# Down projection and result by tokens instead of by channels in a three-layer attention kernel

**Profiler page.** How to read it: one execution, slowest core, us unless ns; L and a number is a source line. 1 busy time by engine, 2 the same in 40 slices (tenths; PEclk the granted TensorE clock), 3 DMA queues, 4 the chain that set the end, 5 groups by cost and what they waited for, 6 DMA issues and landing times.

```text
span 394.5 us, 5746 instructions; the slowest of 8 cores (386.7 to 394.5 us)
## 1 busy us (share of the span) xinstructions
PE 364.4 (92%) x2237; PEld 302.7 (77%) x2237; DVE 209.8 (53%) x571; ACT 198.5 (50%) x276; POOL 56.3 (14%) x55
## 2 busy tenths in 40 slices
PE   0889998999999999898999999898999999989796
PEld 0779986899899999774699999774699899736542
DVE  2554629674913773778601763677410614946633
ACT  1365635474973637546373646446374875313420
POOL 2020005000500022025300010025000100050031
PEclk9999999999999999999999999999999999999999
DMA  3430011001100000039100000036100000080093
GB/s 87 116 81 2 3 57 51 0 2 59 50 0 2 2 0 2 1 56 215 53 2 1 2 1 2 1 55 163 53 2 2 0 2 1 9 207 28 30 163 105
DMA packets 12267, 16.40 MB, mean 42 GB/s; under 512 B 4112, under 2 KB 5584, under 8 KB 12240
## 3 DMA queue, kind: packets, MB, share of 16 engines
q1 hardware_dynamic: 11264, 15.71, 16.2%
q10 hardware_dynamic: 976, 0.33, 0.4%
HBM read 13.80 MB, written 2.23 MB: 41 GB/s over the span
## 4 chain that ended last, share of the span: by engine, by line
PE 75%; DVE 9%; DMA 4%; ACT 4%; issue 4%; POOL 1%; SPq 1%; DVEq 0%; POOLq 0%
PE total L743 15%; PE total L712 12%; PE slot L639 7%; PE slot L640 7%; PE slot L642 7%; PE slot L699 6%; PE total L802 5%; PE slot L633 3%; PE slot L635 3%; PE slot L634 3%; DMA combine_rows<-combine_scratch 2%; PE slot L683 2%; DMA image<-in_x 2%; DVE negmax L976 2%; SPq L332 1%
## 5 line engine op out<-in xcount | busy, mean ns | idle before, releaser
L976 DVE TENSOR_REDUCE negmax<-slot 128x1 f32<-128x1024 f32 x32 | 39.0, 1220 | 53.1 <-PE slot L642 52.9
L743 PEld LDWEIGHTS total<-x,e 128*128 128x128 f32 x512 | 61.9, 192 | 2.3
L712 PE MATMUL total<-values,e0T 128*128 128x128 f32 x512 | 62.7, 276 | 0.0
L712 PEld LDWEIGHTS total<-values,e0T 128*128 128x128 f32 x512 | 61.1, 192 | 1.6
L743 PE MATMUL total<-x,e 128*128 128x128 f32 x512 | 62.4, 275 | 0.0
L479 ACT ACTIVATE e<-slot,negmax 128x1024 f32<-128x1024 f32 x32 | 35.7, 1115 | 48.7 <-DVE negmax L976 48.4
L492 ACT ACTIVATE e<-slot 128x1024 f32<-128x1024 f32 x32 | 32.6, 1018 | 35.0 <-PE slot L642 35.0
L467 ACT ACTIVATE e0T<-slot 128x1024 f32<-128x1024 f32 x32 | 32.7, 1020 | 10.4 <-PE slot L699 10.1
L699 PE MATMUL slot<-ident,e 128*128 128x128 f32 x256 | 33.5, 274 | 3.4 <-ACT e L479 2.8
L518 ACT ACTIVATE silu<-slot 128x512 f32<-128x512 f32 x32 | 19.1, 596 | 32.7 <-PE slot L635 32.7
L494 ACT ACTIVATE e<-e 128x1024 f32<-128x1024 f32 x32 | 33.9, 1059 | 1.0
(11 more groups left out here) (174 smaller groups left out, 603.2 us busy)
## 6 DMA issues: line engine op xcount, KB each, us to landing
combine_rows<-combine_scratch SPq DMA_DIRECT2D x32, 256.0 KB, 8.2
image<-in_x SPq DMA_DIRECT2D x8, 256.0 KB, 3.3
imageT<-in_x_tokens SPq DMA_DIRECT2D x4, 512.0 KB, 4.9
out<-result SPq DMA_DIRECT2D x8, 256.0 KB, 2.0
hidden<-in_L_ffn_W_gate SPq DMA_DIRECT2D x1, 256.0 KB, 5.8
hidden<-in_L_ffn_W_up SPq DMA_DIRECT2D x1, 256.0 KB, 5.9
routed_down<-in_L_ffn_W_down SPq DMA_DIRECT2D x4, 64.0 KB, 2.0
hidden<-in_L_conv_qkv_w ACTq DMA_DIRECT2D x1, 192.0 KB, 4.8
```

Of the source, the lines that this page charges most:

```text
L712: last = eng.matmul(total[k][:, tile(j)], e0T[:, t % 2, tile(m)], values[:, m, :], start=(m == 0), stop=(m == T - 1))
L743: last = eng.matmul(total[k][:, tile(j)], e1[:, t % RING, tile(i)], x1[n % 2][:, t, :], start=False, stop=(t == T - 1 and j == TK - 1))
L976: eng.tensor_reduce(negmax[:, t:t + 1], whole(slot), AX.X, ALU.max, negate=True).then_inc(max_done, 1)
```

**Timings so far.**

| What | Value |
| --- | --- |
| time, median of 3 runs | 397.22 us (395.19 to 397.82) |
| profiled execution, span of the slowest core | 394.5 us (cores 386.7 to 394.5) |
| PE (TensorE matmul) busy | 364.4 us, 92% |
| PEld (weight load, overlaps PE) busy | 302.7 us, 77% |
| DVE (VectorE) busy | 209.8 us, 53% |
| ACT (ScalarE) busy | 198.5 us, 50% |
| POOL (GpSimd) busy | 56.3 us, 14% |
| chain of waits, by engine | PE 75%, DVE 9%, DMA 4%, ACT 4%, issue 4% |
| granted TensorE clock | 9 tenths or more in all 40 slices |

**Reference program.**

```
x: (32, 128, 32, 32) float32          # 128 channels, 1024 tokens an image
# layer 0, attention on channels
h    = group_norm(x, 32 groups) * w + b
q,k,v = split(qkv_w @ h + qkv_b)
x    = x + proj_w @ (softmax(q^T k / sqrt(128)) applied to v) + proj_b
t    = tokens of x                     # (32, 1024, 128)
# layer 1, cosine attention
y    = layer_norm(t);  yn = y / |y|
t    = t + softmax((yn yn^T)^2) @ y
# layer 1, mixture of experts
z    = layer_norm(t)
shared = (silu(z @ shared_gate) * (z @ shared_up)) @ shared_down      # hidden 64
routed = sum over 8 experts of combine[e] * ((silu(z @ Wg[e]) * (z @ Wu[e])) @ Wd[e])   # top 2
out  = (t + shared + routed), turned back to (32, 128, 32, 32)
```

**Patch.** The down projection swaps its operands: a tile of 128 tokens of `hidden` becomes the stationary side and the down weights the moving side, so a product of 512 columns becomes four of 128 columns, and comes out as tokens. VectorE adds it in place to `tokens2`, which is now two buffers, and the store writes tokens; the host turns the layout. The skip transposes on TensorE, ScalarE's copy of them, the buffers `result` and `zeros`, and the matmuls of zeros are gone: the first product into each `total` bank carries the start flag, and the three others of the bank don't.

```diff
-USES: (1, "skip", n - 2), (2, "skip", LAST - 1), (2, "skip", LAST)
+USES: none of these
...
-        tokens2 = sb("tokens2", [P, T, C])
+        tokens2 = [sb(f"tokens2_{i}", [P, T, C]) for i in range(2)]
-        result = sb("result", [P, 2, N])
...
-                    eng.dma_start(out[n][:, cols(k)], result[:, n % 2, cols(k)]).then_inc(stored, 16)
+                    eng.dma_start(out[n][:, k * TK:(k + 1) * TK, :], tokens2[n % 2][:, k * TK:(k + 1) * TK, :])\
+                       .then_inc(stored, 16)
...
-            def read_skip(n):
-                if n > 1:
-                    eng.wait_ge(stored, 16 * K * (n - 1))
-                slot, before = place(n, "skip")
-                eng.wait_ge(slot_filled[slot], before + 1)
-                copy(result[:, n % 2, :], whole(slot)).then_inc(slot_read[slot], 1)
...
             def experts(n):
-                read_skip(n)
                 shared_gate_silu(n)
...
-                    if t == 0 and j == 0:
-                        eng.matmul(total[k][:, :], zeros[:, 0:P], zeros[:, :], start=True, stop=False)
                     last = eng.matmul(total[k][:, tile(j)], e1[:, t % RING, tile(i)], x1[n % 2][:, t, :],
-                                      start=False, stop=(t == T - 1 and j == TK - 1))
+                                      start=(t == 0 and j == 0), stop=(t == T - 1 and j == TK - 1), skip_group_check=True)
...
-            def turn_skip(n):
-                slot = fill(n, "skip")
-                for t in range(T):
-                    last = eng.transpose(slots[slot][:, t // TK, tile(t % TK)], tokens2[:, t, :], ident[:, :])
-                last.then_inc(slot_filled[slot], 1)
...
-                eng.matmul(total[k][:, :], shared_down[:, :], shared_hidden[:, cols(k)], start=True, stop=False)
+                for j in range(TK):
+                    eng.matmul(total[k][:, tile(j)], shared_hidden[:, tile(k * TK + j)], shared_down[:, :],
+                               start=(j == 0), stop=False, skip_group_check=True)
...
-                    last = eng.matmul(total[k][:, :], routed_down[:, q, :], hidden[:, q, cols(k)],
-                                      start=False, stop=(q == Q - 1))
+                    for j in range(TK):
+                        last = eng.matmul(total[k][:, tile(j)], hidden[:, q, tile(k * TK + j)], routed_down[:, q, :],
+                                          start=False, stop=(q == Q - 1 and j == TK - 1), skip_group_check=True)
...
             def add_context(n, k):
+                    if n > 1:
+                        eng.wait_ge(stored, 16 * K * (n - 1))
...
             def write_result(n, k):
-                skip, skips = place(n, "skip")
-                eng.wait_ge(slot_read[skip], skips + 1)
                 eng.wait_ge(total_filled[k], SUM_PLACE["down", n] + 1)
-                eng.tensor_tensor(result[:, n % 2, cols(k)], total[k][:, :], result[:, n % 2, cols(k)], ALU.add)\
-                   .then_inc(total_read[k], 1)
+                half = tokens2[n % 2][:, k * TK:(k + 1) * TK, :].rearrange("p t c -> p (t c)")
+                eng.tensor_tensor(half, total[k][:, :], half, ALU.add).then_inc(total_read[k], 1)
...
-    result = nc.dram_tensor("out", (BATCH, C, N), F32, kind="ExternalOutput").ap()
+    result = nc.dram_tensor("out", (BATCH, P, T, C), F32, kind="ExternalOutput").ap()
```

More of the change, by code:

```diff
@@ L68 @@
 for n in range(2, BATCH):
-    USES += [*attention_uses(n), (1, "skip", n - 2), (0, "shared", n - 2), *expert_uses(n - 2, 0), (2, "combine", n - 2),
+    USES += [*attention_uses(n), (0, "shared", n - 2), *expert_uses(n - 2, 0), (2, "combine", n - 2),
              (2, "cosine", n - 1), *expert_uses(n - 2, 1)]
@@ L74 @@
          *gram_uses(LAST, 0, 6), (2, "normed2", LAST - 1), *gram_uses(LAST, 6, T), (2, "router", LAST - 1),
-         (2, "skip", LAST - 1), (0, "shared", LAST - 1), *expert_uses(LAST - 1, 0), (2, "combine", LAST - 1),
-         *expert_uses(LAST - 1, 1), (2, "normed2", LAST), (2, "router", LAST), (2, "skip", LAST), (0, "shared", LAST),
+         (0, "shared", LAST - 1), *expert_uses(LAST - 1, 0), (2, "combine", LAST - 1),
+         *expert_uses(LAST - 1, 1), (2, "normed2", LAST), (2, "router", LAST), (0, "shared", LAST),
          *expert_uses(LAST, 0), (2, "combine", LAST), *expert_uses(LAST, 1)]
@@ L102, in build @@
         ident = sb("ident", [P, P])
-        zeros = sb("zeros", [P, CHUNK], F32R)
         group_mean = sb("group_mean", [P, P])
@@ L281, in build @@
         block = ctx.enter_context(nc.Block())
-        CONSTANTS = 9 + EXPERTS
+        CONSTANTS = 8 + EXPERTS
         QUERY_LOADS, BIAS_LOADS, GROUP_LOADS, WEIGHT_LOADS = 3, 2, 2, 6 + Q
@@ L363, in _ @@
             eng.memset(ident[:, :], 0.0).then_inc(constants_set, 1)
-            eng.memset(zeros[:, :].bitcast(F32), 0.0).then_inc(constants_set, 1)
             eng.memset(group_mean[:, :], 1.0 / (GROUP * 2 * K)).then_inc(constants_set, 1)
@@ L370, in _ @@
                 eng.memset(first_wins[:, e:e + 1], float(EXPERTS - e)).then_inc(constants_set, 1)
-            eng.wait_ge(constants_set, 6 + EXPERTS)
+            eng.wait_ge(constants_set, 5 + EXPERTS)
             eng.affine_select(out=ident[:, :], in_=ident[:, :], compare_op=ALU.not_equal, fill=1.0, base=0,
@@ L867, in _ @@
             attention(2)
-            turn_skip(0)
             experts(0)
@@ L878, in _ @@
             attention(3)
-            turn_skip(1)
             experts(1)
@@ L918, in _ @@
             context_tile(3, 5)
-            turn_skip(2)
             context_tile(3, 6)
@@ L934, in _ @@
             route(3)
-            turn_skip(3)
             experts(3)
@@ L999, in add_context @@
                     eng.wait_ge(rrows_done, n + 1)
+                    if n > 1:
+                        eng.wait_ge(stored, 16 * K * (n - 1))
                 for j in range(TK):
                     t = k * TK + j
-                    last = eng.scalar_tensor_tensor(out=tokens2[:, t, :], in0=total[k][:, tile(j)],
+                    last = eng.scalar_tensor_tensor(out=tokens2[n % 2][:, t, :], in0=total[k][:, tile(j)],
                                                     scalar=e1_rrows[:, t:t + 1], in1=tokens[n % 2][:, t, :],
@@ L1222, in ln2_stats_half @@
                 eng.wait_ge(total_read[k], SUM_PLACE["context", n] + 1)
-                stats(k, tokens2, ln2_stats, ln2_step)
+                stats(k, tokens2[n % 2], ln2_stats, ln2_step)
             def ln2_variance(n, *halves):
@@ L1236, in normalise2 @@
                 for k in halves:
-                    normalise(k, normed2, tokens2, ln2_negmean, ln2_rstd, normed2_done)
+                    normalise(k, normed2, tokens2[n % 2], ln2_negmean, ln2_rstd, normed2_done)
             def invert_rows(n):
@@ L1434 @@
     scratch = nc.dram_tensor("combine_scratch", [EXPERTS * T, P], F32).ap()
-    result = nc.dram_tensor("out", (BATCH, C, N), F32, kind="ExternalOutput").ap()
+    result = nc.dram_tensor("out", (BATCH, P, T, C), F32, kind="ExternalOutput").ap()
     build(nc, *args, scratch, result)
     r = run_bass_kernel_spmd(nc, per_core, core_ids=list(range(CORES)))
-    return np.concatenate([r.results[i]["out"] for i in range(CORES)], axis=0).reshape(whole.shape)
+    tokens = np.concatenate([r.results[i]["out"] for i in range(CORES)], axis=0)
+    return np.ascontiguousarray(tokens.transpose(0, 3, 2, 1)).reshape(whole.shape)
```

**Forecast.** The prediction took TensorE to bound the kernel where the change acts; zeros -3.4, skips -3.0 and down projection +0.3 us sum to -6.1 us, so 397.2 becomes 391.1 us, range 388.5 to 394.3.

**Effect.** Change in run time: -0.65%.

The changed kernel takes 393.46 us (median of 8 runs, 392.55 to 395.23) against 396.04 us for the kernel before (8 runs, 395.19 to 397.82): a ratio of 0.9935, 95% interval 0.9912 to 0.9959, or 2.6 us faster. The forecast was 6.1 us faster. Executions in which the cores of one die ran at a lower granted clock are left out of all comparisons here.

A forecast was written before the change was run, and what follows sets the result against it.

The forecast's parts named there:

- faster by over 1%: Whole kernel: time falls by more than 1% against the kernel before; chance 0.76.
- the case given 0.19: Whole kernel: time stays within 1% of the kernel before; chance 0.19.
- TensorE bounds the kernel where the change acts: TensorE: busy 92% of the span, 75% of the chain of waits, so time taken from it counts, with an exception.
- The matmuls of zeros gone: Start of each second attention, in the chain on TensorE: eight records of 3.5 us go, counted as -3.4 us.
- Down projection at the same cost: Down projection, four images: 40 products at 0.88 to 0.96 us become eight records of 0.89 us each; +0.3 us over all.
- Skip transposes and their copy gone: Transposes (0.89 us an image) and ScalarE's copy (1.03 us) go: -0.9, -1.2, -0.9 us and nothing; sum -3.0 us.
- Image 1: Skips of image 1: transposes and copy both in the chain, table load can hide under the shared product; -1.2 us.
- The sum: Whole kernel: -3.4 (zeros) - 3.0 (skips) + 0.3 (down projection) = -6.1 us.
- Image 3, forecast nothing: Skips of image 3: VectorE goes from picks to gated product without idle time, its chain starting from the router's logits; nothing.
- The way to slower: Down projection: 320 records at a load's 0.19 us instead of 0.11, about +25 us, time about 416 us; slower 0.05.

**Why the forecast had the direction and missed the size.**

The change is faster because it takes work off TensorE where TensorE sets the end, and the gain is 2.6 us and not 6.1 because the work that goes was over-priced and the work that comes under-priced: together they are worth about 2.8 us. This is shown by both kernels with TensorE kept busy by unread matmuls in its wait for the gated shared product (`shared_hidden`, which VectorE makes from the SiLU), which holds the clock at or near 1.00: 393.11 us without the change and 390.35 us with it, a difference that the intervals leave between about 1.2 and 4.4 us. The forecast was 391.1 us with a range of 388.5 to 394.3, which holds the measured 393.46 us. That is partly luck: the forecast started from 397.2 us, the median of three runs, and eight runs put the kernel before at 396.04. As a gain the range was 2.9 to 8.7 us, and the measured 2.6 us lies just outside it. The chance of 0.76 for "faster by over 1%" went to a case that did not come, since 0.65% lies in the case given 0.19. The steps:

- **TensorE bounds the kernel where the change acts.** Right for the attention and the down projections: with the clock held, the three long stretches of the first images went from 99.47 to 99.02, from 47.33 to 47.15 and from 73.38 to 72.72 us. Without that the third grew, from 73.38 to 73.86 us, as the clock fell in it.
- **The matmuls of zeros gone, forecast -3.4 us.** Wrong by size: they are worth -1.9 us. The step took the durations of the eight records added up, 3.5 us, as their cost. Durations of matmuls overlap. In the kernel before:

```profile
102.66 0.39 PE L742 MATMUL total<-zeros 128*128 128x512 f32 x1
102.89 1.05 PE L743 MATMUL total<-x,e 128*128 128x128 f32 x8
```

  The next matmul starts 0.23 us after the first, though its row says 0.39. With the zeros alone put back into the changed kernel the stretch with two of the eight was 0.48 us longer, so 0.24 us each. The Trainium skill says in "Perfetto Trace Analysis", section "Identifying the Most-Contended Engine", that the busy time of matmuls is not a good measure of how close a kernel is to the roofline, because they are pipelined. The trace agrees that rows of matmuls overlap, 0.39 us long and 0.23 us apart.
- **Down projection at the same cost, forecast +0.3 us.** Wrong by size: +0.35 us for each of four images, +1.4 us if the last image, whose end waits on transfers as well, is counted in full. From start to start ten products (one image's) take 9.11 us wide and 9.46 us narrow. The step had 8.97 us for the ten wide ones from the chain of waits, and 8.9 us for the narrow ones, ten times the 0.89 us of a short run of that shape in the context. The chain of the changed kernel has 1.98 + 7.34 = 9.32 us for the narrow ones, so they were under-priced: 0.93 us each and not 0.89.
- **Skip transposes and their copy gone, forecast -0.9, -1.2, -0.9 and 0 us for the four images.** Measured from the router's logits to the gated shared product: -0.91, -0.52, -0.87 and 0.00 us. Image 1 failed. ScalarE's table load, which had stood between the copy and the SiLU, did hide under the shared product as foretold, but the step looked only at TensorE and ScalarE. VectorE was idle for 1.69 us ahead of the gated shared product in image 0, and only for 0.56 us in image 1, where its own choice of the experts (the picks) ends later. The timeline of the kernel before, then of the changed one (start us, us, engine, line):

```profile
253.94 1.02 ACT L513 ACTIVATE shared_silu<-slot 64x1024 f32<-64x1024 f32 x1
254.16 0.27 DVE L1111 TENSOR_TENSOR combine<-probs,picked 128x64 f32<-128x64 f32 x1
...
254.99 1.22 DVE L1034 TENSOR_TENSOR shared_hidden<-shared_silu,slot 64x1024 f32<-64x1024 f32 x1 [0.56 <-ACT shared_silu L513]
```

```profile
250.33 1.02 ACT L511 ACTIVATE shared_silu<-slot 64x1024 f32<-64x1024 f32 x1 [0.89 <-PE slot L632]
...
252.37 0.27 DVE L1092 TENSOR_TENSOR combine<-probs,picked 128x64 f32<-128x64 f32 x1
252.68 1.22 DVE L1017 TENSOR_TENSOR shared_hidden<-shared_silu,slot 64x1024 f32<-64x1024 f32 x1
```

  The SiLU ends at 251.35 us now, and VectorE takes it up only at 252.68, straight from the picks, with no idle time: so it gained about its 0.56 us and no more.
- **The sum.** 6.1 less 1.5 (zeros), 1.1 (down) and 0.7 (image 1) is 2.8 us, what the two kernels with filled waits differ by. The agreement is closer than the intervals can show, and in the profiled executions of these two the stretches differ by 4.4 us, of which 0.8 lie in the tail and have no explanation here.
- **Image 3, forecast nothing.** Right for shared_hidden, but the forecast stopped there and missed that TensorE would wait longer. Its wait grew from 2.31 to 3.69 us, the granted clock fell to 0.50 (1.2 GHz) behind it on all eight cores, and the write of the routing weights, which the last transfers wait for, was issued 5.02 us after shared_hidden started. Before it was 3.75 to 3.77 us on seven cores of eight, and in the changed kernel with the wait filled 3.75 to 3.76 us on all. The stretch to the last addition grew from 23.7 to 24.9 us. The same wait doesn't cost the same each time: with the zeros put back it was 3.67 to 3.70 us as well, and the write came after 3.77 to 5.02 us. In the whole time the loss nearly cancels against what the kernel before lost itself: filling the waits took 2.9 us off that one and 3.1 us off the changed one.
- **The way to slower**, small products whose weight loads don't hide, did not come: 64 narrow records take 7.17 us from start to start, 0.11 us each, though each load's row says 0.19.

The Trainium skill, "TensorE: Matmul & The Clock Gate", section "What's actually happening", names two states, 1.2 and 2.4 GHz, and says that activity releases the throttle; the traces agree, with 0.50 after the wait and 1.00 when the wait is filled.

**What to carry to other kernels.**

Price a matmul by the distance between starts, in a run of its own shape and on to the second matmul behind the run, and never by the sum of its rows. When work goes from TensorE ahead of a wait for another engine, work out the new wait: it gives only what that engine itself was idle, and the longer idle time of TensorE can drop the clock just where the critical chain goes on. Try unread matmuls in such a wait; 29 of them took 3.1 us off here. They must end with the wait: in the kernel before, on two cores, they started late and put the write of the routing weights 0.87 us back.

**What the runs showed of the hardware that was not expected.**

- Unread matmuls in the waits took 2.9 us off the kernel before although its page shows a granted clock of 9 tenths or more in all 40 slices: the page's core was the one with a mean of 1.000, and the seven others had 0.987 to 0.999. How much of the 2.9 us is the clock's stays open, as that core was the slowest of its execution without any drop.
- More matmuls made a TensorE-bound kernel faster: 390.35 against 393.46 us, with 29 more of 512 columns.
- Waits much shorter than 3.69 us were followed by a drop: 1.90 us in image 0 of the changed kernel on core 7, whose matmuls went from 0.23 to 0.43 us apart a little over 1 us after the wait ended, and 2.30 us in image 3 with the skips back. On other cores the same waits had none, and after waits of 3.67 to 3.70 us, with the zeros back, the next write came 3.77 us after shared_hidden on one core and 5.02 us on another.
- A narrow float32 product with fresh weights for each 128 columns costs 4% more than a wide one with steady weights (9.46 against 9.11 us for ten), though it loads weights four times as often.
